# Folding reciprocal quantiser steps into weights and offsets, and moving an output bias to GpSimd

### What is the reference?

```python
def quant_act(x, alpha, zp, nbits):
    qn, qp = (-2 ** (nbits - 1), 2 ** (nbits - 1) - 1)
    zp_r = round_ste(zp)
    xq = round_ste(jnp.clip(x / alpha + zp_r, qn, qp))
    return (xq - zp_r) * alpha

wq = quant_weight(qkv_w, qkv_alpha, 4)
qkv = jnp.einsum('bnc,oc->bno', x, wq)          # 192 columns: 16 heads of 4, for q, k and v
qkv = qkv.reshape(B, N, 3, NUM_HEADS, C // NUM_HEADS).transpose(2, 0, 3, 1, 4)
q = quant_act(qkv[0] + bias_q, q_alpha, q_zp, 4) * SCALE
k = quant_act(qkv[1] + bias_k, k_alpha, k_zp, 4)
v = quant_act(qkv[2], v_alpha, v_zp, 4)
attn = jax.nn.softmax(jnp.einsum('bhnd,bhmd->bhnm', q, k), axis=-1)
attn = quant_act(attn, attn_alpha, attn_zp, 8)
out = jnp.einsum('bhnm,bhmd->bhnd', attn, v)
out = out.transpose(0, 2, 1, 3).reshape(B, N, C)
return jnp.einsum('bnc,oc->bno', out, wp) + proj_b
```

### What was edited?

The reciprocals of the q, k and v steps are multiplied into the 192 quantised weight columns, and bias over step plus zero point is laid out in one row of 192. The eviction of a projected tile becomes one addition of that row, and the scale and offset of whole batches go. The rounding of batch 0 moves from behind the eighth eviction to behind the sixth. The additions of the output bias to x leave VectorE's steps 9 and 10 and are made by GpSimd, after its part of the first mobius block. TensorE waits for the folded weights, and VectorE waits for GpSimd's additions before it adds the attention's output.

```diff
@@ gpsimd
             scaled_too(0, x)
+            pool.wait_ge(sem["scaled"], TB)
+            pool.wait_ge(sem["scaled_too"], TB)
+            pool.wait_ge(sem["vec2_in"], 16)
+            for b in range(B):
+                xb = x[:, TB * b:TB * b + TB, :]
+                nc.gpsimd.tensor_tensor(xb, xb, per_tile(v_("proj_b"), TB), ALU.add).then_inc(sem["x_biased"], 1)
             pool.wait_ge(sem["projected"], projected("f", T - 1))
@@ vector, in the seventh group of the attention of the first block
                     recip(sm("ia", 3 * H), vec[:, AT["q_alpha"][0]:AT["q_alpha"][0] + 3 * H])
+                    steps = w_aq.rearrange("p (h e) -> p h e", e=HQ)
+                    step(V.tensor_tensor(steps, steps, per_row(sm("ia", 3 * H), HQ), ALU.mult), "w_folded")
+                    mul(sm("offB", 3 * H)[:, 0:2 * H], vec[:, AT["bias_q"][0]:AT["bias_q"][0] + 2 * H], sm("ia", 3 * H)[:, 0:2 * H])
+                    add(sm("offB", 3 * H)[:, 0:2 * H], sm("offB", 3 * H)[:, 0:2 * H], vec[:, AT["q_zp"][0]:AT["q_zp"][0] + 2 * H])
+                    step(V.tensor_copy(sm("offB", 3 * H)[:, 2 * H:3 * H], v_("v_zp")))
+                    step(V.tensor_copy(sm("offsetB", 3 * H * HQ).rearrange("p (h e) -> p h e", e=HQ), per_row(sm("offB", 3 * H), HQ)))
@@ vector, at the entry of the quantised attention
-            def scale_b(b):
-                if b == 0:
-                    dve.wait_ge(sem["dve_step"], count["dve_step"])
-                mul(heads_b(b), heads_b(b), by_head(sm("ia", 3 * H)))
-                add(heads_b(b), heads_b(b), by_head(vectors("q_zp", 3 * H)))
...
             for t in range(T):
                 dve.wait_ge(sem["projected"], projected("b", t))
-                free(V.tensor_copy(z[:, t, 128:192], ps[:, t % 6, 128:192]))
-                taken(t, V.tensor_tensor(z[:, t, 0:128].rearrange("p (h e) -> p h e", e=HQ),
-                                         ps[:, t % 6, 0:128].rearrange("p (h e) -> p h e", e=HQ),
-                                         per_row(vectors("bias_q", 2 * H), HQ), ALU.add))
+                taken(t, V.tensor_tensor(z[:, t, 0:192], ps[:, t % 6, 0:192], sm("offsetB", 3 * H * HQ), ALU.add))
                 if t == T - 3:
-                    scale_b(0)
-            round_b(0)
+                    round_b(0)
             parts_b(0)
@@ vector, add_b and the 32 steps
                 dve.wait_ge(sem["entryP"], 5 * b + 1)
+                dve.wait_ge(sem["x_biased"], b + 1)
...
-                    if n in (9, 10):
-                        xb = x[:, TB * (n - 9):TB * (n - 8), :]
-                        add(xb, xb, per_tile(v_("proj_b"), TB))
-                    if n == 3:
-                        scale_b(1)
@@ tensor
-            pe.wait_ge(sem["w_quant"], 2)
+            pe.wait_ge(sem["w_folded"], 1)
             project("b", tile_T, lambda c: w_aq[:, :], 192)
```

More of the change, by code:

```diff
@@ L1091, in _ @@
             mobius("m", wide["x1"][:, :, :], 5 * D, zF, wide["u"][:, :, :], "y")
-            def vectors(name, n):
-                return vec[:, AT[name][0]:AT[name][0] + n]
             def heads_b(b):
```

### Where does the old version spend its time?

How to read it: one execution, slowest core, us unless ns; L and a number is a source line. 1 busy time by engine, 2 the same in 40 slices (tenths; PEclk the granted TensorE clock), 3 DMA queues, 4 the chain that set the end, 5 groups by cost and what they waited for, 6 DMA issues and landing times.

```text
span 744.1 us, 13373 instructions
## 1 busy us (share of the span) xinstructions
PE 610.6 (82%) x4848; PEld 367.4 (49%) x4848; DVE 539.7 (73%) x1105; ACT 503.5 (68%) x1206; POOL 228.8 (31%) x236
## 2 busy tenths in 40 slices
PE   6579997586788998897887879988789889777986
PEld 2322224254445665565654555644467744455763
DVE  6784325846699988987789777669984667987563
ACT  5449997754277887785765766678668747868752
POOL 6031005103088997785012000000154400045510
PEclk9769997889755555558899989999879999989998
DMA  8500000000000000000000000000000000000000
GB/s 287 172 1 1 1 1 1 0 1 0 1 0 2 1 1 1 1 3 1 1 1 1 1 1 2 2 1 0 1 3 2 2 0 1 0 2 2 2 1 28
DMA packets 9204, 9.88 MB, mean 13 GB/s; under 512 B 2890, under 2 KB 7988, under 8 KB 9012
## 3 DMA queue, kind: packets, MB, share of 16 engines
q1 hardware_dynamic: 9140, 9.04, 3.8%
HBM read 8.51 MB, written 0.52 MB: 12 GB/s over the span
## 4 chain that ended last, share of the span: by engine, by line
PE 45%; DVE 38%; ACT 9%; issue 7%; POOL 1%; DMA 1%; DVEq 0%; ACTq 0%; POOLq 0%
PE ps L1746 6%; PE ps L1579 4%; PE ps L1733 4%; PE ps L1857 3%; ACT arena L626 3%; PE ps L1877 3%; DVE s_nmx L1287 3%; PE ps L1650 2%; DVE s_nmB L1209 2%; DVE s_dss L1369 2%; PE ps L1840 2%; PE ps L1622 2%; PE ps L2140 2%; DVE s_nmD L1479 2%; PE ps L2150 2%
## 5 line engine op out<-in xcount | busy, mean ns | idle before, releaser
L462 POOL TENSOR_SCALAR arena<-arena,s_rB,s_zpu 128x512 uint8<-128x512 f32 x128 | 115.9, 944 | 38.4 <-DVE s_rB L1144 37.1
L664 ACT ACTIVATE arena<-ps,s_nmB 128x512 f32<-128x512 f32 x128 | 86.7, 683 | 33.3 <-DVE s_nmB L1209 32.8
L689 ACT ACTIVATE arena<-ps,s_nmx 128x512 f32<-128x512 f32 (+3 forms) x128 | 60.6, 527 | 51.1 <-DVE s_nmx L1292 50.8
L1209 DVE TENSOR_REDUCE s_nmB<-ps 128x2 f32<-128x1024 f32 x64 | 77.5, 1217 | 9.2 <-PE ps L1733 9.0
L1287 DVE TENSOR_REDUCE s_nmx<-ps 128x1 f32<-128x512 f32 (+3 forms) x128 | 56.6, 483 | 15.9 <-PE ps L1843 15.1
L491 POOL COPY arena<-arena 64x512 f32<-64x512 f32 x16 | 11.6, 724 | 178.9 <-PE ps L2016 176.7
L626 ACT ACTIVATE arena<-ps 128x1024 f32<-128x1024 f32 x64 | 60.9, 1026 | 6.2 <-PE ps L1634 6.2
L1585 PE MATMUL ps<-ones 128*128 128x512 f16 x164 | 45.7, 427 | 23.5 <-ACT s_rn L617 3.6
L1746 PE MATMUL ps<-cst,arena 128*128 128x128 f32 x256 | 60.8, 417 | 0.3 <-ACT arena L656 0.3
L1746 PEld LDWEIGHTS ps<-cst,arena 128*128 128x128 f32 x256 | 48.9, 218 | 14.1 <-issue 8.1
L1733 PE MATMUL ps<-staged 8*128 8x512 f16 x128 | 45.3, 593 | 11.7 <-ACT arena L664 10.8
(11 more groups left out here) (362 smaller groups left out, 1500.2 us busy)
## 6 DMA issues: line engine op xcount, KB each, us to landing
w_d<-in_wqkv SPq DMA_DIRECT2D x2, 768.0 KB
vec<-in_vec SPq DMA_DIRECT2D x1, 1200.0 KB, 10.6
vec<-in_vec SPq DMA_DIRECT2D x1, 960.0 KB, 8.0
w_h<-in_w SPq DMA_DIRECT2D x2, 341.0 KB
x_tok<-in_x SPq DMA_DIRECT2D x1, 512.0 KB, 3.9
arena<-in_w_f SPq DMA_DIRECT2D x2, 256.0 KB, 7.6
rope<-in_rope SPq DMA_DIRECT2D x1, 512.0 KB, 9.2
w_do<-in_wo SPq DMA_DIRECT2D x2, 256.0 KB
```

What stands on the lines that cost most here:

```text
L462: nc.gpsimd.tensor_scalar(u8[:, n % 4, j // 2, :, 2 * (j % 2)], prob[:, n % 2, j * 512:j * 512 + 512], sm("rB", 8)[:, c:c + 1], sm("zpu", ...
L664: nc.scalar.activation(prob[:, n % 2, j * 512:j * 512 + 512], ps[:, j, :], ACT.Exp, bias=sm("nmB", 8)[:, c:c + 1], accum_out=sm("sumB", 8) ...
L689: nc.scalar.activation(probC[:, n % 2, at(qt):at(qt) + w], ps[:, bank, col:col + w], ACT.Exp, bias=nmx[:, TB * b + qt, h:h + 1]).then_inc( ...
L1209: free(V.tensor_reduce(sm("nmB", 8)[:, c:c + 2], ps[:, 2 * half:2 * half + 2, :], X, ALU.max, negate=True), "maxB")
```

### How long did it take before?

| what | value |
| --- | --- |
| time, median of 3 runs | 746.69 us |
| span of the profiled execution | 744.1 us |
| busy share of the span: TensorE, VectorE, ScalarE, GpSimd | 82%, 73%, 68%, 31% |
| 186 to 199 us (entry): TensorE, VectorE, ScalarE, GpSimd busy; granted clock | 11.15, 7.79, 2.23, 0.00 us; 0.76 |
| 199 to 214 us (15 us) | 10.67, 12.35, 10.45, 8.46 us; 0.62 |
| 214 to 220 us (6 us) | 4.10, 5.72, 3.52, 5.14 us; 0.50 |
| 220 to 240 us (20 us) | 17.57, 19.28, 14.67, 17.57 us; 0.50 |
| 240 to 252 us (12 us) | 11.28, 11.35, 9.39, 10.88 us; 0.50 |
| 252 to 286 us (34 us) | 32.93, 30.56, 29.48, 30.89 us; 0.50 |
| 286 to 340 us (54 us) | 49.75, 42.79, 39.68, 43.14 us; 0.51 |

### Did it help?

Run time went down by 1.2%.

The kernel after took 736.27 us (median of 4 runs, 735.73 to 736.62), the kernel before in the same series 746.08 us (4 runs, 743.94 to 747.12). The ratio is 0.9875 with a 95% interval of 0.9852 to 0.9897. That is faster, and by more than the range allowed. The profiled execution has a span of 734.7 us, 9.4 us less than the one before.

A forecast was written before the change was run, and what follows sets the result against it. The prediction took the path as set by VectorE and TensorE in turn, at the entry and in the quantised attention. Sum: 746.7 - 1.7 - 1.5 - 0.8 + 0.4 = 743.1 us, between 740.0 and 745.6.

The forecast's parts named there:

- the first two terms: In the forecast's sum: 1.7 us gained at the entry to the quantised attention and 1.5 us at its fourth step.
- The entry: Entry to the quantised attention: batch 0's scale and offset go, rounding comes earlier, transposes follow the dummies; gain about 1.7 us.
- hide a microsecond of VectorE's gain: At the entry: rounded comes about 2.8 us earlier, but TensorE's two dummy sets, 1.90 and 1.91 us, hide the other microsecond.
- The scale and offset in step 3: Fourth step of the quantised attention: batch 1's 1.01 and 1.50 us leave the chain of waits; 1.5 of 2.5 us gained.
- The bias additions off VectorE: Quantised attention: two additions of 0.68 us each leave VectorE, where they also delay GpSimd a little; 0.8 us gained for both.
- The new small operations in the first attention: On VectorE, in a stage that waits for ScalarE's exponentials: they cost nothing.
- GpSimd's additions beside the centring: GpSimd adds the bias to x while VectorE centres x1 on the path, slowing VectorE: 0.4 us charged.
- the way to a slower kernel: Early quantised attention: earlier start loses the full-clock part of 199 to 214 us, 3.6 us, giving 748.6 us; slower had 0.07.

### Why was the prediction wrong?

The direction was right and the size was not: 743.1 us was forecast, with 740.0 as the lower end, and 736.27 us came. The main cause of the gain is VectorE work that left the path around the quantised attention. In the two traces it makes 4.66 of the 9.4 us of span: 1.96 at the entry, 1.93 up to step 3 and 0.77 in the other steps. Less the 0.92 us that GpSimd's additions cost on VectorE, this is 3.74 us, where the forecast's terms come to 3.6; that they agree so well is luck, as the first two terms are 0.26 and 0.43 us too small and the charge for GpSimd 0.52 us too small. The step that failed is a term that the sum put at nothing without a reason: it held TensorE's clock where it was, so that every matmul kept its duration. The other 4.74 us of span lie in matmuls and stretches whose instructions are the same or gained an addition: 1.38 in the entry's projection, 0.75 ahead of the entry (net of the 0.92) and 2.12 in the local layers, where the granted clock differs between the two traces, and 0.49 in the first attention, just behind the entry and in the causal attention, whose cause stays open.

- **The entry, forecast at 1.7 us: 3.34 us, of which 1.96 is the removed work.** Two sets of dummy matmuls stand in order ahead of the transposes, and as forecast they ran as 16 in one piece, 3.64 us, with the rounding early. That they would hide a microsecond of VectorE's gain did not come: the last two evictions, 0.62 us, now stand between the rounding and the split, and the end of VectorE's split of q came only 1.96 us earlier, counted from the projection's end. In all eight traces the transposes begin 0.25 to 0.27 us behind the split, so that the forecast of 1.7 us came near the removed work partly by luck. What failed in the size was to hold the projection at its 5.03 us. TensorE was at 1.2 GHz for about the first 4.4 us of it in the kernel before and for about 1.5 us in the kernel after, and the projection took 3.65 us. With the removed scale and offset made again in the entry, it took 8.25 us against 6.27 in a kernel without them, both with a projection of 2.84 us: 1.98 us is what the work costs there.
- **The scale and offset in step 3, taken at 1.5 of their 2.5 us: 1.93 us.** They delayed GpSimd's step and slowed its work beside them (8.33 us for eight quantisations, 6.99 without). Put back alone in the kernel after, they brought the stretch back to 12.94 us, from 11.02. The whole time, 738.33 us in runs from 734.07 to 739.74, is too spread to show it.
- **The bias additions off VectorE, forecast at 0.8 us: 0.77 us.** The size was right in this pair of traces. Steps 3 to 31 took 122.88 to 122.95 us in the three kernels with the additions on VectorE, and 121.38 to 122.33 in the five without, so the gain lies between 0.6 and 1.6 us.
- **The new small operations in the first attention, forecast to cost nothing: right.** From the exponentials beside which they run to the last ones of that attention it took 10.05 us, against 10.04 in the kernel before (102.70 to 112.75 us and 103.02 to 113.06 us).
- **GpSimd's additions beside the centring, charged at 0.4 us: the wrong kind of term.** On VectorE they cost more, 0.92 us (a scale of 0.17 us took 1.09). But the time from the first attention to the entry fell by 0.75 us, because the projection behind the delay then ran in 7.03 us in place of 8.21, and the transposes ahead of it ran faster too. A delay of TensorE's work is not simply added where the clock steps between 0.50 and 1.00. When the additions were moved to where GpSimd is idle, the 0.92 us went and the projection was back at 8.13 us. In all eight traces this projection took 7.03 us with a delay in front of it (GpSimd's additions, or in one kernel a row sum of 0.95 us that nothing reads) and 8.13 to 8.31 without. What such a delay does further on is not shown: the next projection took 9.04 us in the kernel after and 7.41 in the four other kernels with a delay, and 8.98 to 9.04 in the three without.
- **What no term held: the clock in the untouched stages.** The local layers took 2.12 us less. Two low stretches of the kernel before, 536 to 544 and 554 to 558 us at 0.57, are at 1.00 in the kernel after, and one of 4 us is low only in the kernel after. One product of 24 matmuls took 4.20 us in the last layer before and 2.94 after, and went the other way, 2.94 to 4.49, in the first. This does not belong to the fold: a kernel with the whole fold and late bias additions has the 245.1 us of the kernel before. It is in part luck: over eight kernels the causal attention and the local layers each came out at one of two values about 2 us apart, and only the trace of the kernel after has the short one of both.

The forecast did name the clock, as the way to a slower kernel: the earlier start would cost 3.6 us of full clock early in the attention. That did not happen. Behind the first transposes the clock stood at 1.00 for 4.3 us in the kernel before (198.29 to 202.6 us) and for 4.7 us in the kernel after (193.89 to 198.6 us). It moved the other way and elsewhere.

The parts alone do not add up to the whole. With the fold alone the kernel took 742.43 us and with the bias moved alone 744.0, against 744.68 for the kernel before beside them, ratios of 0.9958 and 0.9985. Their product is 0.9943; both together gave 0.9875. The stretches in which work was removed do add up in the traces, so the rest lies in the other stretches, whose work is the same. The fold alone spread from 735.5 to 745.64 us in one series without any change. The mean granted clock does not tell such runs apart: it was 0.851 in the two runs of 735.5 us, and 0.851 in three runs of the kernel before of 744.47 to 744.68 us.

The Trainium skill, "TensorE: Matmul & The Clock Gate", section "What's actually happening", says that the slow level is the default and that activity releases it, and that what judges this runs freely and does not restart with a kernel. One product of 2.94 or 4.20 us within one execution, and one kernel spread over 10.1 us, are in keeping with that. One row does not fit a plain reading of it, and the measurement decides: from 252 to 286 us of the kernel before, TensorE was busy for 32.93 of 34 us and the granted clock stood at 0.50.

What stays open: how much of the 9.8 us would remain over many placements of the clock. The kernel after was timed in four runs of one series, which lie within 0.9 us, while its close relatives spread over 1.3 to 10.1 us. Only the traces separate the two shares, with one execution for each kernel, and what places the low stretches is shown for the first projection alone. Kernels in which the clock is held at one level were not tried.

### What carries over to other kernels?

Work that VectorE does between two waits of a latency chain can be worth most of its time, with what it slows on the next engine: here 1.98 us for 1.91 us of operations at the entry, and 1.92 us for 2.51 us in step 3. Read the stretch between two starts of the next engine's work, with and without it. When an engine has queued fillers in order, look where the other engine's own chain ends before the fillers are taken for the limit: here the two ends met, and what counted on VectorE was the end of the split and not the rounding. Before a whole time is believed to a per cent, cut both traces at common instructions: stretches with the same instructions and another duration are not the work of the change, and here they were as large as it, 4.74 us against 4.66.

### What was not expected of the hardware?

- With a delay of about 0.9 us on VectorE ahead of it, a projection on TensorE took 7.03 us, and without it 8.13 to 8.31 us, in all eight traces. The mean granted clock over it was 1.00 with the delay and 0.85 to 0.86 without.
- The same kernel took between 735.5 and 745.64 us in ten runs of one series.
- A VectorE scale of 128x8 that takes 0.17 us took 1.09 us beside GpSimd additions of 128x512, and ended at 137.94, when the two additions had ended as well (2.64 us from 135.28, so 137.92). In the three other kernels with these additions in that place it ended within 0.03 us of them too. The row sums just before it took 1.22 us with and without them. The Trainium skill, "GPSIMD Engine Reference", section "8. Key points", says that GpSimd shares its SBUF interfaces with VectorE and contends with instructions that have two SBUF inputs or run in a two-port mode. The trace agrees as far as it goes: one small operation was held and the row sums were not, and no row shows in which mode the scale ran.
